# A four-layer transformer kernel: wide output projections split over two slots, and a new order of work at the border between narrow and wide heads

### Which function is being tuned?

```python
# every layer, with its own modulation from cond
x = x + attn(ln_mod(x), ln_mod(x)) @ Wo + bo      # 16 heads
x = x + attn(ln_mod(x), context)  @ Wo + bo      # 16 heads
x = x + mlp(ln_mod(x))
# layer 0: head size 8                       H*HD = 128
# layer 1: head size 64, rotary q and k      MID = 1024
# layer 2: head size 64, MLP a * gelu(gate)  MID = 1024
# layer 3: head size 8
def attn(q, k, v):
    sim = einsum('bhnd,bhmd->bhnm', q, k) * HD ** -0.5
    return einsum('bhnm,bhmd->bhnd', softmax(sim), v)
```

### What does the change do?

Each wide output projection is done in two slots: the first sequence at the end of slot n-1, the second in slot n, and n is one slot later than before. Its bank is held from the first half until the residual is added. The MLP slots of layer 2 stay where they were; those of layer 1 move by one. At the borders three orders change: GpSimd normalizes before it rotates in a wide slot that has a narrow output; ScalarE modulates before the exponents' second half in a narrow slot whose MLP up projection comes in the same slot; and an MLP down projection goes ahead of a narrow q and k projection in the same slot.

```diff
 def attention_out_slot(i):
-    return FIRST[i] + (QUADS + 3 if is_narrow(i) else QUADS + 2 if is_rope(i) else QUADS + 1)
+    return FIRST[i] + (QUADS + 3 if is_narrow(i) else QUADS + 3 if is_rope(i) else QUADS + 2)
 def mlp_slot(i):
-    return attention_out_slot(i - PAIRS) + (3 if GLU[layer_of(i)] else 2)
+    return attention_out_slot(i - PAIRS) + 2
+def first_outs_at(n):
+    return [i for i in WIDE_ITEMS if out_slot(i) - 1 == n]
+def soon_up(n):
+    return n in NARROW_NO and any(not among_narrow(i) and norm_slot(i) == n for i in ups_at(n))
+def early_down(i):
+    return among_narrow(i) or i not in TAIL_DOWN and down_slot(i) in NARROW_NO and bool(narrow_qk_at(down_slot(i)))
 def results_at(n):
-    early = [i for i in downs_at(n) if among_narrow(i)]
+    early = [i for i in downs_at(n) if early_down(i)]
...
# ring_places
+        for i in first_outs_at(n):
+            place(("out", i))
+            free[places["out", i][0][0]] = never
         for i in results_at(n):
-            if not among_narrow(i):
+            if is_wide(i):
+                pe += LENGTH["out"]
+                done = dve = max(dve, pe) + BY_VECTOR["out"]
+                free[places["out", i][0][0]] = done
+            elif not is_mlp(i) or not early_down(i):
                 place(("out", i))
...
# GpSimd
             def late_rotation(n):
-                return n in NARROW_NO and n + 1 in WIDE_NO
+                return n in NARROW_NO and n + 1 in WIDE_NO or n in WIDE_NO and any(is_narrow(i) for i in outs_at(n))
...
# ScalarE
+                if soon_up(n):
+                    for i in early_norms_at(n):
+                        modulate(i)
                 if n in SHARED_NO:
                     shift_last(n)
                 if n - 1 in QUAD:
                     exponents(n - 1, 1)
...
-                for i in early_norms_at(n):
-                    modulate(i)
+                if not soon_up(n):
+                    for i in early_norms_at(n):
+                        modulate(i)
...
# TensorE
-            def project_out(i):
+            def project_out(i, seqs=range(NB)):
-                dst = await_place(("out", i))
+                dst = await_place(("out", i)) if 0 in seqs else ring(("out", i))
+                if 0 not in seqs:
+                    pass
...
-                for b in range(NB):
+                for b in seqs:
...
-                last.then_inc(out_projected, 1)
+                if NB - 1 in seqs:
+                    last.then_inc(out_projected, 1)
...
+                for i in first_outs_at(n):
+                    project_out(i, (0,))
                 for i in results_at(n):
-                    if not is_mlp(i):
+                    if is_wide(i):
+                        project_out(i, (1,))
+                    elif not is_mlp(i):
                         project_out(i)
```

More of the change, by code:

```diff
@@ L347, in ring_places @@
         for i in results_at(n):
-            if among_narrow(i):
+            if is_mlp(i) and early_down(i):
                 place(("out", i))
@@ L1511, in project_v8 @@
                 last.then_inc(v8_projected, 1)
-            def project_out(i):
+            def project_out(i, seqs=range(NB)):
                 e = ATT_ITEM[i]
                 blocks = 1 if is_narrow(i) else 8
-                dst = await_place(("out", i))
-                if i == LAST_ITEM:
+                dst = await_place(("out", i)) if 0 in seqs else ring(("out", i))
+                if 0 not in seqs:
+                    pass
+                elif i == LAST_ITEM:
                     pe.wait_ge(last_oT8_ready, 1)
@@ L1594, in _ @@
                         run_idle(5, await_place(("turned", 0, 0))[:, 0:P])
+                for i in first_outs_at(n):
+                    project_out(i, (0,))
                 for i in results_at(n):
-                    if not is_mlp(i):
+                    if is_wide(i):
+                        project_out(i, (1,))
+                    elif not is_mlp(i):
                         project_out(i)
-                    elif not among_narrow(i):
+                    elif not early_down(i):
                         mlp_down(i)
```

### What does the profiler show before the change?

One profiled execution on the slowest core, in us unless ns is written; L12 is line 12 of the kernel. 1 busy time (PEld: TensorE's weight loads), 2 busy tenths in 40 slices (PEclk: granted clock), 3 DMA queues, 4 the chain that ended last, 5 costly groups with the idle time before them and its releaser, 6 DMA issues.

```text
span 737.0 us, 24639 instructions
## 1 busy us (share of the span) xinstructions
PE 703.7 (95%) x10258; PEld 580.7 (79%) x10258; DVE 507.4 (69%) x820; ACT 435.9 (59%) x972; POOL 372.2 (51%) x586
## 2 busy tenths in 40 slices
PE   8999989998999999999999999999999988999888
PEld 7777767786887887887888888888888877777667
DVE  5798967795788789768454456446546476788882
ACT  4667777656345445556475554455474565777764
POOL 5466647999999999889302301101103134253431
PEclk9899999999999999999999999999999999999999
DMA  8400300000000011000003000000000000000000
GB/s 316 196 3 2 117 2 2 2 2 2 2 2 2 3 67 51 3 2 2 2 3 115 2 2 2 3 2 3 1 2 2 2 2 2 2 3 3 3 3 29
DMA packets 5677, 17.75 MB, mean 24 GB/s; under 512 B 1472, under 2 KB 3776, under 8 KB 4800
## 3 DMA queue, kind: packets, MB, share of 16 engines
q1 hardware_dynamic: 5568, 16.18, 5.9%
HBM read 15.65 MB, written 0.52 MB: 22 GB/s over the span
## 4 chain that ended last, share of the span: by engine, by line
PE 74%; DVE 13%; POOL 4%; issue 4%; ACT 4%; DMA 0%; POOLq 0%; ACTq 0%; DVEq 0%
PE ps L1526 9%; PE ps L1326 9%; PE ps L1460 8%; PE ps L1502 7%; PE ps L1461 6%; PE ps L1371 6%; DVE top L1110 6%; PE ps L1292 5%; PE ps L1311 5%; DVE shifted L1123 4%; PE ps L1394 4%; PE ps L1301 4%; PE ps L1407 3%; PE ps L1357 3%; PE ps L1483 2%
## 5 line engine op out<-in xcount | busy, mean ns | idle before, releaser
L884 ACT ACTIVATE probsT<-ps 128x512 f32<-128x512 f32 x216 | 122.4, 601 | 137.7 <-PE ps L1371 134.8
L1110 DVE TENSOR_REDUCE top<-ps 128x8 f32<-128x1024 f32 x128 | 156.4, 1222 | 32.0 <-PE ps L1292 23.3
L1123 DVE TENSOR_TENSOR shifted<-ps,top 128x1024 f32<-128x1024 f32 (+1 forms) x128 | 141.0, 1102 | 4.4
L713 POOL TENSOR_TENSOR var_eps<-mean_var,epsilon 128x2 f32<-128x2 f32 x47 | 9.6, 204 | 258.4 <-DVE mean_var L1052 258.3
L791 POOL TENSOR_TENSOR qk<-unrotated,small_sb 128x512 f32<-128x512 f32 x64 | 99.3, 1571 | 11.8 <-ACT unrotated L961 11.8
L907 ACT COPY oT<-ps 128x256 f32<-128x256 f32 x128 | 41.7, 384 | 91.5 <-PE ps L1483 91.5
L1371 PE MATMUL ps<-small_sb,shifted 64*128 64x64 f32 x2048 | 89.5, 227 | 3.1 <-DVE mod_sum L1082 1.4
L1326 PEld LDWEIGHTS ps<-v,probsT 128*64 128x64 f32 x2048 | 65.0, 137 | 32.8 <-issue 23.9
L1371 PEld LDWEIGHTS ps<-small_sb,shifted 64*128 64x128 f32 x2048 | 76.9, 140 | 12.5 <-issue 5.9
L1175 DVE TENSOR_TENSOR by_cos<-unrotated,small_sb 128x512 f32<-128x512 f32 x64 | 70.4, 1118 | 23.7 <-ACT unrotated L961 21.9
L797 POOL TENSOR_TENSOR qk<-by_cos,qk 128x512 f32<-128x512 f32 x64 | 84.5, 1340 | 0.0
(11 more groups left out here) (133 smaller groups left out, 1311.9 us busy)
## 6 DMA issues: line engine op xcount, KB each, us to landing
wide_w<-weights_dram SPq DMA_DIRECT2D x4, 2048.0 KB, 8.6
w_sb<-weights_dram SPq DMA_DIRECT2D x3, 512.0 KB, 12.7
wide_w<-mod_w_dram SPq DMA_DIRECT2D x1, 1408.0 KB, 10.8
small_sb<-small_dram SPq DMA_DIRECT2D x1, 1233.5 KB, 7.8
w_sb<-weights_dram SPq DMA_DIRECT2D x4, 256.0 KB, 11.8
w_sb<-weights_dram SPq DMA_DIRECT2D x1, 768.0 KB, 14.1
xs<-x_dram SPq DMA_DIRECT2D x4, 128.0 KB, 3.5
out_dram<-xs SPq DMA_DIRECT2D x4, 128.0 KB, 1.8
```

The costliest lines, as they stand in the source:

```text
L884: nc.scalar.activation(probsT[PROBS_AT[n]][:, :, HALF * half:HALF * half + HALF], ring(("turned", n, half)).rearrange("p (j n) -> p j n", ...
L1110: nc.vector.tensor_reduce(top[k % 2][:].rearrange("p (h b) -> p h b", h=banks), score_blocks(n), AX.X, ALU.max, negate=True).then_inc(top_ ...
L1123: nc.vector.tensor_tensor(shifted[k % 2][:, 0:some * each, :].rearrange("p (h b) m -> p h b m", b=each), score_blocks(n)[:, 0:some], top[k ...
```

### What were the times without the change?

| | |
|---|---|
| median of 3 runs | 738.24 us |
| profiled execution | 738.82 us |
| its span | 737.0 us |
| TensorE busy (PE) | 703.7 us, 95% |
| VectorE busy (DVE) | 507.4 us, 69% |
| ScalarE busy (ACT) | 435.9 us, 59% |
| GpSimd busy (POOL) | 372.2 us, 51% |
| PE share of the chain that ended last | 74% |
| wide output projections, L1526, matmul | 512 in 59.8 us |

### What happened to the run time?

Change in run time: +0.93%.

The changed kernel takes 744.38 us, the median of 5 runs (743.51 to 746.29), against 736.66 us for the kernel before in 5 runs (735.29 to 739.03). The ratio estimated from the runs is 1.0093 with a 95% interval of 1.0078 to 1.0107: slower, by 7.7 us between the medians and by 6.9 us by the ratio. The forecast was 736.0 us with a range of 731.5 to 741.0, so the time lies outside of it. The forecast started from 738.2 us, the median of three runs of the kernel before; later runs of that kernel put its median at 736.66 us (5 runs), and at 737.42 (19) and 737.88 us (13) beside the experiments, so differences of about 1 us between medians of different kernels say little.

A forecast was written before the change was run, and what follows sets the result against it. TensorE was taken to bound the kernel where the change acts. From 738.2 us, minus 3.7 and 0.5, plus 2.4, came 736.4, set slightly lower at 736.0 us, range 731.5 to 741.0.

The forecast's parts named there:

- the held bank: Rotary stage: a half-done projection holds one of four PSUM banks, costing 0.3 us on each of eight items, 2.4 us.
- The first border: Narrow heads to wide: normalizing before rotating removes 2.04 us of TensorE idle and about 1.7 us of lowered clock, 3.7 us.
- The earlier orders of slots 25 to 30: Slots 25 to 30: the earlier modulation and earlier down projection may give 0.5 us.
- The plain stage: Plain wide stage: with six banks there, the split loses nothing.
- The strongest way to the slower side: Rotary items: three banks stall TensorE about 1 us each and idle lowers the clock, 742.5 us; slower by over 0.5%: 0.16.

### Why was the prediction wrong?

**The main cause.** The change holds one PSUM bank for a whole slot in a stage where the ring of results has only four. With three left, TensorE's transposes of the scores must go into a bank that its transposes of the heads (the transposes back) filled just before, and wait 0.55 us for ScalarE to copy it out. With the split kept and each half given a bank that is freed at once, the kernel took 738.26 us against 744.38: 6.1 us of the 7.7 us lost. With the rotary projections whole again it took 736.28 us. With whole projections whose bank was held for a slot, the same six waits of 0.55 us came between slots 40 and 64, so they come from the held bank and not from the split. The Trainium skill ("PSUM — Partial Sum Buffer", "Summary: rules for kernel authors") says to guard PSUM by the bank when a bank is read while a matmul runs. This kernel's ring is guarded so, and the trace shows what the guard costs when no other bank is free: the wait ends with the copy that empties the bank.

**The step that failed** is the size of that term. The prediction named the held bank, the four banks of the rotary stage, and the collision of the two kinds of transposes, and put 0.3 us on each of eight rotary items, 2.4 us in all. Between slots 40 and 64, by the starts of VectorE's maxima, which come once a slot, the changed kernel is 7.88 us longer than the kernel before. Six rotary items have their second half there, so that is 1.3 us an item, and 7.10 us of it, 1.2 us an item, went when each half had its own bank. Of these 7.10 us the six waits for the copy are 3.3 us. Other waits of TensorE that went or shrank with the held bank are 2.3 us: for the division of the heads, for the input of an MLP and for a residual. The remaining 1.5 us is TensorE's own busy time (173.84 against 172.31 us), which no run explains. The row for the copy was at hand: it takes 0.65 us for two halves and starts only when the transposes back have ended, so nothing that TensorE does next covers it. The 0.3 us of the prediction is less than half of it, without a reason given, and leaves out what a later start of TensorE does to VectorE and GpSimd.

**What the prediction didn't see** is the division of the heads. VectorE's two cosine products took 2.42 us in the kernel before and 3.28 us in the changed one. The division behind them ended late and TensorE waited 0.6 us, four times. The whole difference is in the first product, 0.73 against 1.59 us: GpSimd's sums for the rotary embedding ended 0.18 us after its start in the kernel before and 1.04 us after it in the changed one. With the second product behind the division TensorE's wait went, and slots 40 to 64 shrank by 3.06 us in the trace; in the medians the kernel gained 1.5 us, which the intervals don't set apart from nothing. With own banks as well, these slots took 172.46 us, 1.21 less than in the kernel before. The two causes overlap: own banks alone already took 1.0 us off the waits for the division. The Trainium skill ("SBUF — State Buffer", "SBUF: two separate sides") says that a VectorE operation with two SBUF inputs and a GpSimd operation that reads SBUF lock each other out of a shared port pair. The trace agrees: the product that started 0.86 us further ahead of the end of GpSimd's sums took 0.86 us longer.

**The first border was right on the trace.** The prediction gave 3.7 us for the late normalization, 2.04 us of waiting and 1.7 us at a granted clock of 0.66. In the changed kernel the wait is gone, the clock reads 1.00 there, and slot 38 comes 3.43 us earlier on the trace, 3.16 us of it gained between slots 36 and 38. The split takes a part back at once, so that slot 40 is 2.6 us earlier. The earlier orders of slots 25 to 30, counted at 0.5 us, gave 0.15 us by slot 36. The medians show less of all this: the kernel with whole rotary projections, whose trace keeps the gain at the border, took 736.28 us against 737.42 for the kernel before, 1.1 us and not clear of noise. The profiled execution of the kernel before (738.82 us) was one of its longer ones.

**The plain stage was right.** Eight plain items are split as well, and slots 72 to 92 take 138.24 us against 138.26. More idle time ahead of the weight loads of the output projections, 15.3 against 7.2 us, looked like a price for each half, but it doesn't show in the slots there.

**The second border was missed.** The prediction counted the new orders as a gain of 0.5 us and looked only at the first border. ScalarE's modulation ahead of the exponents' second half makes TensorE wait 1.38 us in slot 96. After that wait the granted clock read 0.54 for 3 us in this profile, so most of that stretch ran at the lower level of 1.2 GHz, and the MLP up projection took 4.89 us against 3.69; slots 92 to 100 are 1.87 us longer. With the modulation put back there the stretch took 52.10 us on the trace instead of 54.30, but the kernel 744.56 us, so its share in the usual execution isn't shown.

**The odds.** The strongest way to the slower side was stated as 1 us a rotary item with a lower clock on top, 742.5 us in all, and the chance of being slower by over 0.5% as 0.16. The first part is nearly what happened, with 1.2 us an item; the second is not, as the granted clock stayed at 1.00 between slots 40 and 64. The table of busy time said that TensorE has no slack in this stage, 29.90 of 30 us, and that was reason to give every new wait its full length.

### What carries over to other kernels?

Work that is split over two stages holds its buffer between them, and where buffers are few that can cost more than evening out the work can bring: here 6.1 us, against nothing to gain on an engine that was already busy 29.90 of 30 us. If it must be split, give each half a buffer that its reader frees at once. Where the bounding engine is full, price each new wait at its full length, by the rows of the operation that it waits for, and look at every place where a rule for a border applies.

### What did the runs show of the hardware?

The time of a VectorE product of 128x512 fp32 with both inputs in SBUF depends on what GpSimd is doing when it starts. It took 0.69 us in the kernel before where it started 0.11 us ahead of a GpSimd product, which then took 1.72 us instead of 1.27. It took 0.73 us where GpSimd's sums had 0.18 us left, 1.59 us where they had 1.04 us left, and up to 1.77 us. In the changed kernel other work had moved by one half projection, under 2 us, and that was enough to lengthen two such products from 2.42 to 3.28 us together.

The granted clock after a short wait of TensorE is not the same from one kernel to the next. Two kernels had the same wait of 1.38 us in the same order of work, with TensorE busy 1.20 and 1.21 us in the 3 us that end with it. After it the granted clock read 0.54 over 3 us in one profile and 1.00 in the other, and the eight slots around it (92 to 100) took 54.30 and 52.85 us.
